# Graph layer pair on 8 cores: adj streamed once as 0/1 marks, its check moved beside the kept blocks' matmuls, each z block used at once

### What is the reference?

```python
def adjacent_mat(adj):
    adj = adj + eye(N)
    dinv = where(sum(adj, 1) > 0, sum(adj, 1) ** -0.5, 0)
    return dinv[:, None] * adj * dinv[None, :]

def L0(x, adj):
    return (adj @ adjacent_mat((adj + adj.T) * 0.5)) @ x

def L1(x, adj, W_seq, a1, a2, W_out, b_out):
    seq = (x @ W_seq).reshape(N, H, 32)
    s1, s2 = einsum('nhd,d->hn', seq, a1), einsum('nhd,d->hn', seq, a2)
    scores = leaky_relu(s1[:, :, None] + s2[:, None, :], 0.2) + (1 - adj) * -65500
    hidden = einsum('hij,jhd->ihd', softmax(scores), seq).reshape(N, D)
    return elu(hidden @ W_out + b_out)

x = layernorm(x + L0(x, adj))
x = layernorm(x + L1(x, adj, ...))
```

### What was edited?

adj is streamed once by rows (its own rows kept, the others through a ring of three buffers). VectorE compares each row block with a threshold and writes the 0/1 marks straight into TensorE's tiles; ScalarE takes the row sums with a copy that accumulates. Seven of z's 16 blocks are summed in seven PSUM banks during the stream; the marks of the other nine are kept and their matmuls (288) come behind the stream. The check loads the upper triangle of adj and of adj_t again, in 27 chunks of at most 896 columns with two buffers for each, between the steps for z. The scale rs is written to memory and read back in one row for all partitions. Each z block is split in two parts out of PSUM and used at once in y = marks times z: 128 matmuls for four row blocks in four banks, and all four y end with the last z block. The features and scores of all four blocks come behind that. a1 and a2 are loaded as 32 values per partition, once, and repeated by the reader's access pattern.

The core of the diff; the tiles' places, the semaphores, the listing of the extra nodes and the general way are left out:

```diff
 @block.sync
             for k in range(NB):
-                s = k % 3
-                if k >= 3:
-                    sp.wait_ge(summed, k - 1 if k >= 4 else 1)
-                sp.dma_start(rows_of(k)[:], adj_b[k]).then_inc(rows_in[s], 16)
-                if k >= 3:
-                    sp.wait_ge(checked, k - 2)
-                sp.dma_start(t_stage[s][:], adj_tb[k]).then_inc(rows_in[s], 16)
+                if k < OB:
+                    sp.dma_start(own_rows[k][:], adj_b[k]).then_inc(own_in[k], 16)
+                else:
+                    if k >= OB + 3:
+                        sp.wait_ge(kept_marked, k - 2)
+                        sp.wait_ge(summed, k - 2)
+                    sp.dma_start(rows_of(k)[:], adj_b[k]).then_inc(ring_in[(k - OB) % 3], 16)
...
-                if k == 5:
+                if k == 4:
+                    for vec, tile in zip((a1, a2), a_vec):
+                        sp.dma_start(tile[:], row_of(vec)).then_inc(a_in, 16)
                     sp.dma_start(w_early[:], w_v).then_inc(w_in, 16)
-                    for vec, tile in zip((a1, a2), a_rows):
-                        sp.dma_start(tile[:].rearrange("p (h d) -> p h d", d=DH),
-                                     vec.rearrange("(a b d) -> a b d", a=1, b=1).to_broadcast([P, H, DH])).then_inc(a_in, 16)
...
+            sp.wait_ge(mask_ready, OB)
+            sp.wait_ge(rs_out, 16)
+            sp.dma_start(rs_row[:], row_of(rs_flat)).then_inc(rs_here, 16)
+            for c, (k, lo, hi) in enumerate(chunks):
+                u = c % 2
+                if c < 2:
+                    sp.wait_ge(v_ready, NB)
+                    sp.wait_ge(late_done, LATE)
+                else:
+                    sp.wait_ge(checked, c - 1)
+                sp.dma_start(a_part[u][:, 0:hi - lo], adj_b[k][:, lo:hi]).then_inc(chunk_in[u], 16)
+                if c >= 2:
+                    sp.wait_ge(compared, c - 1)
+                sp.dma_start(t_part[u][:, 0:hi - lo], adj_tb[k][:, lo:hi]).then_inc(chunk_in[u], 16)
...
 @block.vector
+            def mark(k):
+                rows_here(dve, k)
+                if k >= 3:
+                    dve.wait_ge(unit_done, k - 2)
+                nc.vector.tensor_scalar(late_cols(k)[:], rows_of(k)[:, SIDE:N].rearrange("p (j c) -> p j c", c=P),
+                                        MARK, None, ALU.is_gt).then_inc(late_marked, 1)
+                nc.vector.tensor_scalar(kept[:, :, k, :], rows_of(k)[:, 0:SIDE].rearrange("p (j c) -> p j c", c=P),
+                                        MARK, None, ALU.is_gt).then_inc(kept_marked, 1)
...
+            def check(c):
+                k, lo, hi = chunks[c]
+                u, w = c % 2, hi - lo
+                dve.wait_ge(chunk_in[u], 32 * (c // 2 + 1))
+                nc.vector.scalar_tensor_tensor(out=t_part[u][:, 0:w], in0=a_part[u][:, 0:w], scalar=1.0, in1=t_part[u][:, 0:w],
+                                               op0=ALU.mult, op1=ALU.not_equal, accum_out=faults[:, c:c + 1]).then_inc(compared, 1)
+                if c == 0:
+                    dve.wait_ge(rs_here, 16)
+                nc.vector.scalar_tensor_tensor(out=a_part[u][:, 0:w], in0=a_part[u][:, 0:w], scalar=rs[:, k:k + 1], in1=rs_row[:, lo:hi],
+                                               op0=ALU.mult, op1=ALU.mult).then_inc(scaled, 1)
...
 @block.tensor
+            def late_unit(k):
+                pe.wait_ge(late_marked, k + 1)
+                pe.wait_ge(diag_ready, k + 1)
+                pe.wait_ge(v_ready, k + 1)
+                for j in range(LATE):
+                    for n, v in enumerate((v_hi, v_lo)):
+                        mm = nc.tensor.matmul(acc[:, j, :], late_cols(k)[:, j, :], v[:, k, :], start=(k == 0 and n == 0), stop=(k == NB - 1 and n == 1))
...
+            def mix(js, rows):
+                for j in js:
+                    pe.wait_ge(zlo_ready, z_order.index(j) + 1)
+                    if j < OB:
+                        pe.wait_ge(own_plain, OB - j)
+                    for i in rows:
+                        marks = kept[:, i, j, :] if i < OB else e_cols[i - OB][:, j, :]
+                        for n, z in enumerate((z_hi[j], z_lo[j])):
+                            mm = nc.tensor.matmul(acc[:, y_bank[i], :], marks, z[:], start=(j == z_order[0] and n == 0), stop=(j == z_order[-1] and n == 1))
+                        if j == z_order[-1]:
+                            mm.then_inc(y_done, 1)
+                return mm
...
+            kept_part(LATE + 6, first)
+            spread_nodes()
+            kept_part(LATE + 6, second)
+            mix([7, 6], extra)
+            mix([5, 4, 3], every)
+            kept_part(LATE + 7, range(NB))
+            mix([2], every)
+            kept_part(LATE + 8, first)
+            judge()
+            kept_part(LATE + 8, second)
+            mix([1, 0], every)
...
-                for i in range(OB + EB):
-                    y_block(i)
+                turn(0)
+                turn(1)
+                features(0)
+                turn(2)
+                features(1)
+                turn(3)
+                features(2)
                 gather(0)
+                features(3)
                 gather(1)
-                turn_x1(near, OB + EB - 1, x1[OB + EB - 1])
                 gather(2)
-                features(near, True, OB + EB - 1)
-                gather(OB + EB - 1)
+                gather(3)
```

More of the change, by code:

```diff
@@ L87, in graph_kernel @@
         ones_row = at("ones_row", 22 * K, [P, P], F32R)
[L88 to L95, removed]
@@ L157, in graph_kernel @@
[L157 to L161, removed]
+        t_hi = [at(f"t_hi{u}", (24 + 4 * u) * K, [P, CT, P], F32R) for u in range(2)]
+        t_lo = [at(f"t_lo{u}", (26 + 4 * u) * K, [P, CT, P], F32R) for u in range(2)]
@@ new lines, in graph_kernel @@
+        g_sums = [at(f"g_sums{i}", (64 + 8 * i) * K, [P, N]) for i in range(2)]
+        g_a = at("g_a", 64 * K, [P, HALF])
+        g_t = at("g_t", 68 * K, [P, HALF])
+        g_hi = at("g_hi", 72 * K, [P, HALF], F32R)
+        g_lo = at("g_lo", 76 * K, [P, HALF], F32R)
+        g_v = [at("g_v_hi", 80 * K, [P, D], F32R), at("g_v_lo", 82 * K, [P, D], F32R)]
+        g_x = at("g_x", 84 * K, [P, D])
+        f_cols = at("f_cols", 88 * K, [P, NB, P])
+        fc_hi = at("fc_hi", 96 * K, [P, NB, P], F32R)
@@ new lines, in check, with checks @@
+            def check(c):
+                k, lo, hi = chunks[c]
+                t = a_part[c % 2][:, 0:hi - lo]
+                act.wait_ge(scaled, c + 1)
+                nc.scalar.activation(t, t, ACT.Square, scale=2.0, bias=exps[:, 2:3]).then_inc(squared, 1)
+                act.wait_ge(squared, c + 1)
+                nc.scalar.activation(t, t, ACT.Square, bias=exps[:, 2:3], accum_out=faults[:, NC + c:NC + c + 1]).then_inc(checked, 1)
+            def checks(g):
+                for c in range(first_of[g], first_of[g + 1]):
+                    check(c)
@@ new lines, in _ @@
+            act.wait_ge(rs_turned, 1)
+            nc.scalar.copy(rs_turn[:], ps_pick[0:NB, 0:P]).then_inc(rs_kept, 1)
+            for k in range(NB):
+                sum_rows(k)
+                if k >= 1:
+                    lead_v(k - 1)
+            lead_v(NB - 1)
+            act.wait_ge(consts, 6)
+            for n in range(LATE):
+                lead_z(n)
+            for g in range(6):
+                checks(g)
+                lead_z(LATE + g)
+                if g == 4:
+                    act.wait_ge(pair_got, 1)
+                    nc.scalar.copy(pair_rows[:], pick_rows.rearrange("p (b i) -> p b i", i=P)).then_inc(pairs_kept, 1)
@@ L765, in _ @@
                     nc.scalar.copy(dense_pT[:], ps_t).then_inc(full.d_copied, 1)
-                lead_hidden, elu_exp = tail(full)
                 for b in range(OB):
-                    lead_hidden(b)
-                    elu_exp(b)
+                    lead_hidden(full, b)
+                for b in range(OB):
+                    elu_exp(full, b)
             act.nop()
@@ new lines, in checks, with mark_exact, choose_way @@
+            def checks(g):
+                for c in range(first_of[g], first_of[g + 1]):
+                    check(c)
+            def mark_exact():
+                dve.wait_ge(checked, NC)
+                dve.wait_ge(compared, NC)
+                pick(nc.vector.tensor_scalar(faults[:], faults[:], EXACT, None, ALU.is_le))
+                nc.vector.tensor_reduce(exact[:], faults[:], AX.X, ALU.min).then_inc(exact_ready, 1)
+            def choose_way():
+                dve.wait_ge(verdict, 1)
+                pick(nc.vector.tensor_scalar(choice[:, 0:1], pick_exact[:, 0:1], -1.0, float(P), ALU.mult, ALU.add))
+                nc.vector.tensor_scalar(flag[:], choice[:, 0:1], choice[:, 2:3], 0.5, ALU.max, ALU.is_gt).then_inc(flag_ready, 1)
@@ new lines, in _ @@
+            rest_v(NB - 1)
+            dve.wait_ge(scale_ready, NB)
+            nc.vector.tensor_tensor(w_z[:], dinv_s[:], root[:], ALU.mult).then_inc(wz_ready, 1)
```

(168 more changed lines are left out.)

1172 lines of the change are left out of this document (523 added, 649 removed).

### What does the profiler show before the change?

How to read it: one execution, slowest core, us unless ns; L and a number is a source line. 1 busy time by engine, 2 the same in 40 slices (tenths; PEclk the granted TensorE clock), 3 DMA queues, 4 the chain that set the end, 5 groups by cost and what they waited for, 6 DMA issues and landing times.

```text
span 378.0 us, 3062 instructions; the slowest of 8 cores (338.8 to 378.0 us)
## 1 busy us (share of the span) xinstructions
PE 239.3 (63%) x1091; PEld 192.4 (51%) x1091; DVE 190.4 (50%) x295; ACT 134.6 (36%) x180; POOL 91.1 (24%) x114
## 2 busy tenths in 40 slices
PE   2376897000000007499979955988988999998590
PEld 2364675000000005388767743766867888787570
DVE  2688890000000029777879257877662465631643
ACT  0698893000000005589475156821411114120020
POOL 5335410000000004646620144597050000000001
PEclk9887999555555556879999969878998999999695
DMA  7999920000000099857785602450334000000001
GB/s 190 315 338 330 339 104 5 5 5 5 8 9 8 14 374 364 288 218 250 250 295 206 250 0 61 134 197 2 111 113 194 0 2 0 0 2 0 1 3 60
DMA packets 18085, 47.71 MB, mean 126 GB/s; under 512 B 5264, under 2 KB 9360, under 8 KB 13712
## 3 DMA queue, kind: packets, MB, share of 16 engines
q1 hardware_dynamic: 17616, 44.84, 35.0%
q0 software_dynamic: 448, 2.62, 1.8%
HBM read 46.93 MB, written 0.52 MB: 126 GB/s over the span
## 4 chain that ended last, share of the span: by engine, by line
PE 30%; SPq 19%; DMA 14%; DVE 13%; issue 10%; POOL 6%; ACT 5%; POOLq 0%; DVEq 0%; ACTq 0%
DMA t_stage<-adj_t 14%; SPq L395 12%; PE acc L1262 8%; PE acc L1316 8%; SPq L405 6%; PE acc L1342 5%; DVE t_stage L875 4%; PE acc L1400 2%; PE acc L1307 2%; POOL deg L511 1%; POOL deg L509 1%; POOL deg_pow L513 1%; ACT v_hi L597 1%; PE acc L1368 1%; DVE held L912 1%
## 5 line engine op out<-in xcount | busy, mean ns | idle before, releaser
L1262 PE MATMUL acc<-v_hi,now_hi 128*128 128x512 f32 x128 | 59.1, 462 | 109.8 <-DVE v_lo L776 109.8
L1262 PEld LDWEIGHTS acc<-v_hi,now_hi 128*128 128x128 f32 x128 | 29.0, 226 | 120.8 <-issue 114.3
L875 DVE SCALAR_TENSOR_TENSOR t_stage<-a_stage,t_stage 128x2048 f32<-128x2048 f32 x14 | 32.0, 2287 | 82.9 <-DMA t_stage<-adj_t 82.8
L1262 PE MATMUL acc<-v_lo,now_hi 128*128 128x512 f32 x128 | 57.3, 447 | 0.0
L584 ACT CAST now_hi<-t_stage 128x1024 fp32r<-128x1024 f32 x16 | 16.8, 1047 | 101.3 <-DVE t_stage L871 96.2
L509 POOL TENSOR_SCALAR deg<-row_sums 128x1 f32<-128x1 f32 x16 | 9.8, 613 | 157.6 <-DVE t_stage L875 148.6
L871 DVE SCALAR_TENSOR_TENSOR t_stage<-t_stage,rs,rs_row 128x1024 f32<-128x1024 f32 x32 | 39.7, 1282 | 0.4
L1262 PE MATMUL acc<-v_hi,kept 128*128 128x512 f32 x96 | 37.9, 395 | 0.3 <-ACT held L612 0.3
L1262 PE MATMUL acc<-v_lo,kept 128*128 128x512 f32 x96 | 37.4, 390 | 0.0
L1262 PEld LDWEIGHTS acc<-v_lo,now_hi 128*128 128x128 f32 x128 | 28.9, 226 | 6.4
L1316 PE MATMUL acc<-z_hi,c_hi 128*128 128x512 f32 x64 | 25.9, 404 | 0.3 <-issue 0.3
(11 more groups left out here) (224 smaller groups left out, 445.2 us busy)
## 6 DMA issues: line engine op xcount, KB each, us to landing
t_stage<-adj_t SPq DMA_DIRECT2D x16, 1024.0 KB, 9.8
a_stage<-adj SPq DMA_DIRECT2D x14, 1024.0 KB, 7.3
x_tile<-x SPq DMA_DIRECT2D x16, 256.0 KB, 10.2
own_rows<-adj SPq DMA_DIRECT2D x2, 1024.0 KB, 9.9
own_cols<-adj_t SPq DMA_DIRECT2D x2, 1024.0 KB, 6.7
w_early<-w_seq SPq DMA_DIRECT2D x1, 1024.0 KB, 12.8
w_raw<-w_seq SPq DMA_DIRECT2D x1, 1024.0 KB, 8.2
wo_raw<-w_out SPq DMA_DIRECT2D x1, 1024.0 KB, 5.0
```

The costliest lines, as they stand in the source:

```text
L875: nc.vector.scalar_tensor_tensor(out=t_stage[s][:], in0=rows_of(k)[:], scalar=1.0, in1=t_stage[s][:], op0=ALU.mult, op1=ALU.add, accum_out ...
L1262: mm = nc.tensor.matmul(acc[:, j, :], rows[:, j * P:(j + 1) * P], v[:, k, :], start=(first and n == 0), stop=(last and n == 1))
```

### How fast was the old version?

| | before |
|---|---|
| time, median of 3 runs | 378.68 us (378.39 to 379.55) |
| span of the profiled execution, its slowest core | 378.0 us |
| spans of the 8 cores | 338.8 to 378.0 us |
| busy share TensorE matmul, VectorE, ScalarE, GpSimd | 63%, 50%, 36%, 24% |
| moved by DMA, mean rate | 47.71 MB, 126 GB/s |
| TensorE busy from 66 to 132 us | 0.00 us |
| mean granted TensorE clock, slowest core | 0.814 |

### What happened to the run time?

Run time went down by 9.2%.

The changed kernel takes 343.74 us (median of 4 runs, 342.52 to 344.22); the kernel before took 379.12 us on the same chip. The ratio is 0.9077 (95% interval 0.9045 to 0.911): faster, but 74 us above the forecast of 270 and outside its range. The profiled execution spans 342.4 us, and its cores lie between 331.8 and 342.4 us, where those of before lay between 338.8 and 378.0.

What follows compares the result with a forecast made beforehand. The prediction took three successive stretches: loading and marking to 87 us, then TensorE's matmuls, transposes and lists with 16 us of waiting (123 us), then 60 us after the last z block. Sum 270 us, range 250 to 294.

Steps and rivals of the forecast that it cites:

- The gain: Stalled adj stream before the change: cutting the a1 and a2 loads from 4,096 to 256 pieces gains some 70 us.
- The wait behind the check's chunks: After the stream: two chunk buffers and program order make TensorE wait, taken as 16 us.
- The stream: First stretch: 21 MB at 338 GB/s take 62 us; with start, a loads and last block it ends near 87 us.
- The tail: After the last z block: features of four blocks, 36 us plus 12 for three more and 12 for normalising and splitting, 60 us.
- The way to slower: Scale row, 1 MB from one 8 KB source, moves at 256 KB in 77.5 us, delaying every check: 390 us; slower has chance 0.03.
- its 123 us between them: Between the first stretch and the last: TensorE's matmuls 99 us, transposes and lists 8, waiting 16.

### Why was the prediction right in its sign and wrong in its size?

- **The gain: right, and it is the main cause of the measured outcome.** The prediction said that the repeated loads of a1 and a2 stop the stream and that narrowing them gains some 70 us. The old kernel with nothing but that edit went from 378.9 to 306.8 us, 72.1 us less; the changed kernel with the wide loads put back went from 343.7 to 420.6 us. So the whole of the 35 us that the change gained, and more, comes from the two narrowed loads; everything else in the change costs 36.9 us. The reason given for the gain, that time goes by the number of pieces, was half right: loads of as many 128-byte pieces as before, but from different rows of x, cost the old kernel about 2 us, so the number alone doesn't do it, the common source does. Nor did the narrow loads land at the rate of the wide ones: the forecast's 5 us were 10.3.
- **The wait behind the check's chunks: here the forecast failed.** It put the time after the stream at 107 us of TensorE's work and 16 us of waiting for the two chunk buffers and the program order, a term with no working behind it. The work was right: with the check left out that stretch took 102 us, all of it matmul. The waiting was 73 us, not 16: the stretch took 175 us. In 60 of the 73 TensorE is still, in 57 of them for VectorE, whose marks of the extra nodes' rows and whose splits of z stand in program order behind chunks of the check. Leaving out only the chunks' loads, with all passes kept, took the stretch to 123 us and the kernel to 290.3 us, so 53 us are the transfers' share; leaving out the passes as well took the kernel to 271.5 us, another 19. A chunk's load starts only when ScalarE has finished with the buffer, so each buffer goes through a transfer of 4.5 us and four passes of together 4.4 us one after the other, 9.3 us a round, for two chunks. The forecast had held VectorE's 39 us of passes against TensorE's 107 and seen room (VectorE's two passes took 46.3 us, and ScalarE's two, which it didn't name, 45.1); it never added up one buffer's round. Four buffers of half the size in the same memory took 20 us off, to 323.4 us, with the same bytes. That they took no more goes with the transfers: half a chunk landed in 4.5 and 6.2 us where a whole one took 3.9 and 5.1. How the other 33 us divide between refills that start late and transfers that are slow stays open.
- **The clock: not in the sum.** While TensorE waits in pieces its granted clock falls, to a mean of 0.80 in that stretch, against 1.00 (2.4 GHz) where the check is left out and it never pauses. The same matmuls are busy 115.0 us in the one and 102.0 in the other. These 13 us are the rest of the 73, beside the 60 of waiting.
- **The stream: 16 us too short.** It was put at 87 us, 62 of them by bytes at 338 GB/s; the first z block is split at 103.4 us, and DMA moved 216 GB/s over the stream. The 21 MB of the forecast are adj and x alone; w_seq, which it names with them, adds 1 MB, 3 us. Two things more stand in the chain of waits, and no kernel was run to isolate either. A load of 1 MB of adj, issued right behind a1, a2 and w_seq, was waited for during 18.5 us, where the median of these loads is 8.0. And in the seventh to tenth block GpSimd makes the products of w_seq with a1 and a2, and VectorE, in program order, waits for them before its split of v, on which the next matmuls wait; these blocks come 6.4 to 6.5 us apart. The chain of waits of the changed kernel there, start us, us, what:

```profile
52.12 2.50 POOL w_prod L560 x2
55.25 0.74 DVE v_lo L795
56.53 1.26 DVE kept L769
58.58 2.50 POOL w_prod L560 x2
61.70 0.74 DVE v_lo L795
```

  VectorE begins the last two blocks, which have no such products, 4.1 us after the ones ahead of them (at 87.3, 91.4 and 95.5 us). The three gaps between come to 6.5, 5.2 and 6.8 us; in them VectorE makes two passes of 2.3 us over its own rows, to find their largest values, and once waits 3.75 us for a sum from TensorE. So the products may cost some 9 us (4 blocks times 2.3) and these steps some 6 (18.5 less three times 4.1); both are estimates from the trace.
- **The tail: nearly right.** 60 us were expected from the last z block on, 64 measured, and 64 too in the kernel without the check.
- **The way to slower: rightly given little weight.** The fear was that the scale row, 1 MB read from one 8 KB source for all partitions, moves as slowly as the wide loads of a1 and a2. It landed in 6.0 us. The price set on it, 390 us, doesn't follow from the rate that was named: 1 MB at 256 KB in 77.5 us takes 310 us by itself, and 155 if the two loads that landed together are counted together.

That the forecast of 270 us is close to the 271.5 us of the kernel without any check is chance: its stream and tail were together 19 us too short, and its 123 us between them were 21 more than that kernel's 102.

### What carries over to other kernels?

Look first for the slices in which nothing moves: here one pair of loads, 0.5 MB in all, cost 72 us. Narrowing them in the old kernel gave 306.8 us; with the rewrite of the whole schedule on top it was 343.7. When work is moved beside other work through a few buffers, don't compare the engines' sums; add up one buffer's round (transfer, every pass, until it is free) and divide by the number of buffers, with the time of a transfer as it is at that size and number: here cutting the chunks in half didn't shorten it. Work that nobody waits for, as a check, holds up the matmuls when it stands in program order ahead of the steps that release them, on the same engine; an order that avoids this wasn't tried here.

### What did the runs show of the hardware?

- Two loads of 2,048 pieces, in which every piece reads the same 128 bytes of device memory, landed in 77.5 us (66.4 us in the changed kernel with them put back) and held the whole core's DMA at 5 to 14 GB/s; as many pieces from different rows landed in 17.1 us. The spread of the cores went with it: those of the kernel before spanned 338.8 to 378.0 us, those of the same kernel with narrow loads 296.8 to 304.1. (In one of its runs the kernel before took 356.6 us, with no core above 354.9: how long its slowest cores take varies.) A repeated source isn't slow in itself: 128 reads of one 8 KB row landed in 4.5 to 6.1 us and 128 reads of one 2 KB row in 3.4 to 6.7.
- Whether the 256 pieces that are left (128 for each vector, which all read that vector's 128 bytes) still cost something is open. They landed in 9.5 to 16.0 us for 16 KB each, and a 1 MB load issued right behind them and the 1 MB of w_seq was waited for during 18.5 us in the changed kernel, where the median of these loads is 8.0. Nothing was run that separates the two.
- Cutting a load in half doesn't halve its time here. Loads of 448 KB with two buffers landed in 3.9 and 5.1 us, loads of 224 KB with four in 4.5 and 6.2. Up to VectorE's marks of the extra rows the DMA engines were busy 0.57 of the time at 171 GB/s with the first (103 to 176 us) and 0.78 at 178 GB/s with the second (100 to 169 us). The pieces are shorter (1,792 bytes a row and not 3,584) and more loads are under way at a time; no run tells the two apart.
